# Tiles of 282 rows in place of 288 in the expert stage of a routed feed-forward kernel

## What was changed

One constant: 94 partitions in place of 96 hold a tile. `TR` becomes 282, `REGION` 2330. `EXPERT_TILES` and `MAX_TILES`, computed from it, stay 8 and 30.

```diff
-TC = 96
+TC = 94
 CH = 3
 TR = CH * TC
 REGION = NTOK + TR
```

## What the kernel has to compute

```python
# B, S, H = 2, 1024, 256 (2048 tokens); 16 heads over 77 context rows
x = x + tanh(g_xattn[0]) * cross_attention(layernorm(x), ctx)
x = x + tanh(g_ffn[0]) * ffn(layernorm(x))

def ffn(x):                                   # E, I, K = 8, 1024, 2
    logits = x_flat @ gate_w.T
    top_v, top_i = top_k(logits, K)           # two experts for each token
    probs = softmax(top_v)
    for e in range(E):
        hidden = silu(x_flat @ wg[e].T) * (x_flat @ wu[e].T)
        acc += combine[e][:, None] * (hidden @ wd[e].T)
```

## The kernel as it stood

| | |
|---|---|
| time, median of 3 runs (lowest, highest) | 536.14 us (534.56, 537.47) |
| time of the profiled execution | 536.06 us |
| its span | 534.5 us |
| granted TensorE clock over the span | 0.968 |
| busy share of the span | PE 90%, PEld 84%, DVE 61%, ACT 49%, POOL 39% |
| share of the chain of work that ended last | PE 72%, POOL 8%, DVE 7%, DMA 2% |
| DMA over the span | 50.45 MB, mean 94 GB/s |

### Profiler output for the unedited kernel

The page is one execution under the profiler, slowest core; times in us unless marked ns, Lnnn a source line. Parts: engine busy times, 40 slices in busy tenths (PEclk is TensorE's granted clock), DMA queues, the critical chain, the costliest instruction groups (busy, mean ns, idle before and its releaser), DMA issues.

```text
span 534.5 us, 10825 instructions
## 1 busy us (share of the span) xinstructions
PE 481.5 (90%) x3439; PEld 447.4 (84%) x3440; DVE 324.9 (61%) x813; ACT 264.1 (49%) x583; POOL 209.8 (39%) x207
## 2 busy tenths in 40 slices
PE   1898988899998389999999999999999999999970
PEld 0566767787787289999999999999999999999960
DVE  4785776786876466467467468458458458444440
ACT  2534755566555264365455455355355356343430
POOL 6496575658767552123024024033033033032032
PEclk9999998999999679999999999999999999999995
DMA  7930000009111439236225225325325320121121
GB/s 271 351 114 0 1 0 2 2 13 343 41 40 62 160 108 331 111 47 178 98 46 172 106 47 168 105 45 170 108 45 169 110 45 8 35 45 12 29 23 15
DMA packets 18978, 50.45 MB, mean 94 GB/s; under 512 B 3521, under 2 KB 11585, under 8 KB 15617
## 3 DMA queue, kind: packets, MB, share of 16 engines
q1 hardware_dynamic: 8288, 19.87, 11.1%
q10 hardware_dynamic: 3168, 19.82, 10.6%
q0 software_dynamic: 7488, 10.35, 10.1%
HBM read 33.94 MB, written 16.62 MB: 95 GB/s over the span
## 4 chain that ended last, share of the span: by engine, by line
PE 72%; POOL 8%; DVE 7%; issue 6%; ACT 2%; DMA 2%; POOLq 1%; DVEq 0%; SPq 0%; ACTq 0%
PE ps L1068 39%; PE ps L1078 19%; PE ps L957 4%; PE ps L1091 2%; POOL rstd L495 2%; POOL p_sb L472 2%; POOL x_all L518 2%; PE ps L1056 2%; PE ps L873 1%; PE ps L832 1%; PE ps L921 1%; PE ps L941 1%; DVE mx L1255 1%; DMA x_all<-in_x 1%; DVE s_sb L1240 1%
## 5 line engine op out<-in xcount | busy, mean ns | idle before, releaser
L1068 PE MATMUL ps<-xt,w_hi 128*128 128x288 f32 x1024 | 199.3, 299 | 1.2 <-issue 0.7
L571 POOL DMA_INDIRECT out<-y,idx x48 | 74.9, 1560 | 239.7 <-DVE y L1470 231.7
L1068 PEld LDWEIGHTS ps<-xt,w_hi 128*128 128x128 f32 x1024 | 156.5, 190 | 1.7 <-issue 1.7
L1078 PE MATMUL ps<-ht,w_hi 128*128 128x288 f32 x512 | 120.2, 295 | 0.8 <-DVE ht L1456 0.8
L1068 PE MATMUL ps<-xt,w_lo 128*128 128x288 f32 x512 | 110.0, 296 | 0.0
L1451 DVE TENSOR_TENSOR hid<-sg,ps 128x288 f32<-128x288 f32 x128 | 57.9, 452 | 70.9 <-ACT sg L745 70.7
L745 ACT ACTIVATE sg<-ps 128x288 f32<-128x288 f32 x128 | 52.8, 412 | 94.3 <-PE ps L1068 94.1
L1078 PEld LDWEIGHTS ps<-ht,w_hi 128*128 128x128 f32 x512 | 88.5, 188 | 1.0 <-DVE ht L1456 1.0
L1068 PEld LDWEIGHTS ps<-xt,w_lo 128*128 128x128 f32 x512 | 82.8, 190 | 0.0
L1456 DVE TENSOR_TENSOR ht<-hid,ht 128x288 fp32r<-128x288 f32 x128 | 58.3, 456 | 39.0 <-ACT ht L749 36.9
L749 ACT CAST ht<-hid 128x288 fp32r<-128x288 f32 x128 | 55.5, 434 | 42.0 <-DVE hid L1451 42.0
(11 more groups left out here) (154 smaller groups left out, 604.8 us busy)
## 6 DMA issues: line engine op xcount, KB each, us to landing
w_raw<-in_wg_t ACTq DMA_DIRECT2D x6, 1024.0 KB, 4.8
w_raw<-in_wu_t ACTq DMA_DIRECT2D x6, 1024.0 KB, 4.8
w_raw<-in_wd_t ACTq DMA_DIRECT2D x6, 1024.0 KB, 5.1
xs_t<-xs SPq DMA_DIRECT2D x17, 297.0 KB, 3.0
xs<-pad_rows SPq DMA_DIRECT2D x12, 297.0 KB, 8.9
x_all<-in_x SPq DMA_DIRECT2D x4, 512.0 KB, 7.0
w_raw<-in_wg_t SPq DMA_DIRECT2D x2, 1024.0 KB, 6.3
w_raw<-in_wu_t SPq DMA_DIRECT2D x2, 1024.0 KB, 8.7
```

The source lines that it names most:

```text
L571: pool.indirect_dma_start(out_rows, bass.IndirectOffsetOnAxis(ap=idx[0:TC, c:c + 1], axis=0), y[0:TC, c, :], None, bounds_check=NTOK - 1, ...
L1068: mm = pe.matmul(ps[2 * (i % 2) + m][:, 0:TR], lhsT=w[:, m, k * FI + i * P:k * FI + (i + 1) * P], rhs=xt[:, part, k, :], start=(k == 0 and ...
L1078: mm = pe.matmul(ps[4 + c][:, 0:TR], lhsT=w[:, 2, j * D + c * P:j * D + (c + 1) * P], rhs=ht[:, part, j, :], start=(j == 0 and part == 0 a ...
```

## Expected

The prediction took TensorE to run without a gap in the expert stage, with slower loads and pad writes delaying its start. Its terms, -6 + 8 + 2 + 9 = +13 us, gave 549 us, range 533 to 564.

## Timing with the edit

The edit cost 10.5% of the run time.

The changed kernel takes 592.79 us (median of 4 runs, 589.73 to 594.56) against 536.42 us for the kernel before on the same chip: a ratio of 1.105, 95% interval 1.101 to 1.109, or 56 us more. The number of instructions is unchanged at 10825, so there are still 16 tiles (48 scatters into `out`, three to a tile).

A forecast was written before the change was run, and what follows sets the result against it.

The forecast's parts named there:

- matmuls of 282 columns save up to 6 us: Expert stage on TensorE: six columns fewer per matmul lose 0.38 us per tile of 144 matmuls, 6 us over 16 tiles.
- the tiles stay 16: Tile count of the expert stage: stays 16 if no expert has over 564 rows; the fullest was put at 557.
- the load of 94 rows goes over two engines: Transfer of a tile's rows: with whole, equal shares two engines carry all; landing goes from 2.9 to about 11 us.
- The rival forecast: Row transfers: spread over all engines in unequal shares, nothing waits, the 6 us remain, 530 us; chance of faster 0.2.
- the first load costs 8 us, the second 2 more: Start of the expert stage: the first load is on the chain of waits, +8 us; the second comes about 2 us late.
- Later loads hide: Steady state: a load is issued some 13 us before its transposes, so a landing of 11 us just hides.
- pad writes on two engines hold the third load, +9 us: SyncE's two pad writes must land before the third load; slower writes and an 8 us longer load: about +9 us.
- 18 us were reckoned: SyncE's two pad writes: 9 us each on two engines, some 18 in all in place of 12 from issue to release.
- a few us for it: Weight loads on the same engines as the slow transfers could add a few us, outside the sum of +13 us.
- Loads and pads together: Start of the expert stage: the terms for first load, second load and pad writes, +8, +2 and +9 us.

## Looking back

### Why the prediction was right in its direction and wrong in its size

**The main cause, and the step that failed.** The changed kernel took 592.8 us, 56 more than the kernel before, and not the 549 us forecast (13 more), above the range of 533 to 564. The forecast asked how 94 rows are shared among the DMA engines for the loads and the pad writes, and left out the third transfer whose row count the same constant sets: the scatter of result rows into `out` by GpSimd. Its sum had no term for it, and it is the largest part, 38.0 of the 56 us: with the scatters alone put back to 96 rows the changed kernel took 554.8 us. The opposite edit, 94 of 96 rows scattered in the otherwise old kernel, took 563.5 us (one run), some 26 us over the kernel before. A scatter of 94 rows moves the same data in 768 packets in place of 112, lands in 8.2 us in place of 3.4 (medians), and takes 2.6 us of GpSimd's time in place of 1.6. The next tile's result may only be written when the three scatters of the tile before have landed, and TensorE's transposes wait for that writing. With 80 rows the cost was not there (534.9 us, 96 packets).

**Where the scatters' time is lost.** In the kernel with 94-row scatters and all else moved at 96 rows (558.6 us against 532.2 us with the scatters at 96 too), a tile without a disturbance took 19.9 to 20.3 us, all but one of 21.5, as with whole scatters (19.9 to 20.0): the longer landing alone hides. But GpSimd stood idle for 7 to 8 us in the middle of three tiles' scatters, and these tiles and two behind them took 15 us more in all. Another 9 us are lost at the end, where nothing hides the last tiles' scatters (32.3 us from the last transposes to the end, in place of 23.1). That the pauses delay the tiles is read from the chain of waits; no run took them away alone.

**The forecast said: matmuls of 282 columns save up to 6 us.** About right. With all transfers at 96 rows and the computation at 282 the kernel took 532.2 us, 1.2% below the kernel before (0.7 to 1.7%). Twelve matmuls took 1.55 us in place of 1.60, and three tiles 59.9 us in place of 60.7, which is 0.27 us a tile and 4.3 us for 16 tiles, a little under the 0.38 us a tile that time per column would give.

**It said: the tiles stay 16.** Right; the instruction counts are equal. The fullest expert's 557 rows fit into 564.

**It said: the load of 94 rows goes over two engines, since 94 is 2 x 47.** Right for SyncE's transfers: its packets are 94 rows and two closings where they were 96 and 16, and the early pad writes fell from some 340 to 43 GB/s. The rival forecast, shares of unequal size on all engines and 530 us, is out for these transfers. The Trainium skill, "DMA: Bandwidth & Descriptors", on why a DMA increments its semaphore by 16, gives the rule that the number of engines is the largest up to 16 that divides the slowest dimension of both sides; by that rule 94 gives two, and the trace agrees with its 96 packets.

**It said: the first load costs 8 us, the second 2 more.** Too much: landing rose by 6.1 us (2.92 to 9.04), not by 8, and the transposes of the second tile came 6.5 us later than before (213.2 against 206.7), so the second load added next to nothing. With the loads alone at 94 and all else moved at 96 rows the kernel took 537.1 us and with the loads at 96 too 532.2: 4.9 us, or 6.8 by the ratios to the kernel before in the two sessions. Later loads hide, as forecast: from the third tile's transposes to the end the kernel with loads and pads at 94 but scatters at 96 rows took 301.5 us, the one with everything at 96 rows 302.7.

**It said: pad writes on two engines hold the third load, +9 us.** The mechanism was right and the size was half: 17.7 us came back when, with the scatters at 96, the pads too went back to 96 rows (554.8 to 537.1 us; 17.0 by the ratios). From the issue of the first write to the landing of both, 18 us were reckoned, for engines with nothing else to do, in place of 12; the changed kernel shows 31 us, of which SyncE took 15.3 to issue the pair. The next expert's weight loads, 3 MB, and the six pad writes by GpSimd ran in the same stretch. That they held the two engines is likely, the forecast had allowed a few us for it, and it was not tried by itself.

**The start of the stage came out near its sum by luck.** Loads and pads together were forecast at 19 us and cost 22.6 (554.8 - 532.2): the loads were put too high (10 against 5 to 7) and the pads too low (9 against 17 to 19).

**The scatters cost more beside slow loads.** Scatters at 94 rows cost 26.4 us when loads and pads are at 96 (558.6 against 532.2) and 38.0 us when those are at 94 too. So some 12 us are owed to both together. All of it lies behind the third tile's transposes, where the loads alone cost nothing; the longest landing of a scatter was 16.5 us with both and 12.4 us with loads and pads at 96 rows. The chain of waits of the changed kernel, 430 us to the end, has that landing in it:

```profile
433.56 16.48 DMA out<-y,idx
...
453.41 1.11 PE ps L1056 x6
454.53 2.73 PE ps L1068 x12
```

That the long loads on two engines hold up the scatters' packets on those engines fits this, and was not tested further.

**A smaller term that the sum lacked.** After its 19.6 us of waiting for the third load TensorE ran at a granted clock of 0.50 (1.2 GHz) for 4 us, and twelve matmuls took 2.88 and 2.25 us before they took 1.56 again: about 2 us for this one stall. The waits for the scatters bring it on again: behind the landing of 16.5 us twelve matmuls took 2.73 us, at a granted clock of 0.57 from 454.5 to 457.3 us.

### What to carry to other kernels

Before a tile's row count is changed, list every transfer whose outer dimension it sets, and ask of each how it is shared among the 16 engines; here two rows fewer gained 1% in the computation and lost 11% in the transfers (592.8 against 532.2 us). Computation and transfers can have different sizes: with 94 partitions computed and 96 moved, the gain was kept. And a transfer that is hidden today needs a term in the sum all the same, with its slack beside it: the scatters' chain had 20 us a tile; 9 us for issuing three of them and 8 us until the last had landed still fitted in, and with 7 to 8 us of pause among them they did not.

### What the runs showed of the hardware that was not expected

- An indirect write of 94 rows has seven small packets more for each row: 768 packets in place of 112 for 96 rows and 96 for 80 rows. It lands in 8.2 us, against 3.4 us.
- With such writes GpSimd stood idle for 6.7 to 8.3 us before the 11th, the 21st and the 41st, in the middle of a tile's three, in all three kernels that had them. What it waits for, the trace doesn't show.
- A direct write of pads issued by GpSimd took a median of 15.5 us with 94 rows against 7.3 with 96, beside weight loads in both. SyncE's early pad writes ran at 43 GB/s in place of 331 to 350.
